# Adding x to the shared output inside the experts, and a reordered second attention, in a fused decoder layer pair

### What is the reference?

```python
x = x + L0_xattn(layernorm(x), ctx)
x = x + L0_ffn(layernorm(x))       # below
x = x + L1_xattn(layernorm(x), ctx, ctx)   # 16 heads of 16, softmax over 64 keys
x = x + L1_ffn(layernorm(x))       # int8 fake-quantised gate/up/down

def _L0_ffn_ref(x, Wg, W1, b1, W2, b2, Ws1, bs1, Ws2, bs2):
    top_vals, top_idx = jax.lax.top_k(xf @ Wg, 2)          # 8 experts, top 2
    top_w = jax.nn.softmax(top_vals, axis=-1)
    h = jax.nn.relu(jnp.einsum('td,edf->tef', xf, W1) + b1)
    sparse = jnp.einsum('te,tef,efd->td', combine, h, W2) + combine @ b2
    shared = jax.nn.relu(xf @ Ws1 + bs1) @ Ws2 + bs2       # every token
    return sparse + shared
```

### What was edited?

In the experts, the x of each shared tile is loaded into the output buffer (`load_add`, 256 KB, at the end of a step of SyncE's queue), VectorE adds the bias row to it (`bias_x`), and `output` adds the product to that instead of the bias alone; so y holds x plus the shared output. Attention 1 loads only that row, without GpSimd's `add_shared`; its normalised rows and all that follow come one step earlier in the programs. K's blocks of batches 1 to 3 are copied by DMA into cleared memory instead of being masked; the mask, wq and bq loads are issued by ScalarE; the addition of V's bias comes at VectorE's step 5; GpSimd's first steps are written out. The rounding of the later feed-forward weights comes two tiles later.

```diff
 # experts, sync
+            def load_add(i, four):
+                par = four % 2
+                if past(i, 2):
+                    sp.wait_ge(st_y[par], turns(i - 2, par))
+                sp.dma_start(y_out[:, par, :, :], d["x1"][bass.ds(i * SLOT, SLOT), :].rearrange("(k p) c -> p k c", p=P)
+                             ).then_inc(ld_add[par], 16)
...
-            LAG = 4
+            LAG, ADD = 4, 3
...
                 both(t, four)
                 if past(t, 1):
                     load_pieces(t - 1)
+                if not isinstance(t, int) or t >= ADD:
+                    load_add(t - ADD, (four - ADD) % 4)
...
                 both(t, t % 4)
+                if t < SHARED + ADD:
+                    load_add(t - ADD, (t - ADD) % 4)
 # experts, vector
+            def bias_x(i, four):
+                par = four % 2
+                if not shared_tile(i):
+                    return
+                dve.wait_ge(ld_add[par], turns(i, par))
+                nc.vector.tensor_tensor(y_out[:, par, :, :], y_out[:, par, :, :],
+                                        b2[:, 0:D].unsqueeze(1).to_broadcast([P, 2, D]), ALU.add).then_inc(biased, 1)
...
-                                                          scalar=UNSCALE, in1=b2[:, bass.ds(e * D, D)],
+                                                          scalar=UNSCALE,
+                                                          in1=y_out[:, par, r, :] if shared else b2[:, bass.ds(e * D, D)],
...
-            expert_steps(dve, [(2, split), (2, weights_low), (3, output)], {0: choose, 1: scale_b1, 3: place_first, 4: place_second,
-                          SHARED + 5: maxima(0), SHARED + 6: maxima(1), SHARED + 7: maxima_down, SHARED + 8: scales,
+            expert_steps(dve, [(2, split), (2, weights_low), (3, bias_x), (3, output)], {0: choose, 1: scale_b1, 3: place_first, 4: place_second,
+                          SHARED + 7: maxima(0), SHARED + 8: maxima(1), SHARED + 9: maxima_down, SHARED + 10: scales,
 # attention 1, sync
                 if i >= 2:
-                    sp.wait_ge(shared_added, i - 1)
-                sp.dma_start(xall[:, i, :], d["x1"][i * P:(i + 1) * P, :]).then_inc(ld_x[par], 16)
-                sp.dma_start(y_sh[:, par, :], d["y"][i * P:(i + 1) * P, :]).then_inc(ld_y[par], 16)
+                    sp.wait_ge(weighed, 2 * (i - 2) + 1)
+                sp.dma_start(xall[:, i, :], d["y"][i * P:(i + 1) * P, :]).then_inc(ld_x[par], 16)
+            def copy_blocks(heads):
...
+                    for h in heads:
+                        rows = slice(h * (D // H), (h + 1) * (D // H))
+                        sp.dma_start(KD[rows, 1:B, :, :, h * KEYS:(h + 1) * KEYS].rearrange("p b m n k -> p (b m n) k"),
+                                     pr["k16"][rows, 1:B, :, :, :].rearrange("p b m n k -> p (b m n) k")
+                                     ).then_inc(ps_["blocks"], 16)
-            run([(0, load)], {1: [load_params], 2: [load_late], 8: [turn_row], 9: [turn_weights]})
+            run([(0, load)], {3: [load_bv, load_late], 7: [copy_blocks(range(4))], 9: [copy_blocks(range(4, 8))],
+                              13: [turn_row], 14: [turn_weights]})
 # attention 1, tensor
-            run([(6, transpose_top), (4, transpose_x), (8, transpose_o), (5, query), (7, values), (5, rough), (8, project),
-                 (6, exact)])
+            run([(5, transpose_top), (3, transpose_x), (7, transpose_o), (4, query), (6, values), (4, rough), (7, project),
+                 (5, exact)])
 # attention 1, gpsimd
-            run([(0, gather), (1, add_shared), (4, add_bo), (9, power(mv2, rstd2, stats_out, rstd_out, xn4_done)),
-                 (2, power(mv, rstd, stats_in, rstd_in, xn_done))],
-                {4: [mask_low(0)], 11: [mask_low(1)], 19: [mask_low(2)], 27: [mask_low(3)]})
+            gather(0, 0)
+            gather(1, 1)
+            clear()
+            power_in(0, 0)
+            gather(2, 0)
+            power_in(1, 1)
+            mask_low(0)()
+            gather(3, 1)
+            run([(0, gather), (2, power_in), (8, power(mv2, rstd2, stats_out, rstd_out, xn4_done)),
+                 (4, add_bo)],
+                {4: [zero(1)], 5: [zero(2)], 6: [zero(3)]},
+                {gather: 4, power_in: 2})
 # attention 1, vector
-                {1: [masks_first], 14: [sigmoid], 10: [mask_high(1)], 18: [mask_high(2)], 26: [mask_high(3)]})
+                {3: [masks_first], 4: [mask_high(0)], 5: [values_first], 14: [sigmoid]})
```

More of the change, by code:

```diff
@@ L1053, in prepare_second @@
         "bqrow": sb("bqrow", [P, D]), "bq16": sb("bq16", [P, D], F16), "bv": sb("bv", [P, D]),
-        "k32": sb("k32", [P, DC, B * KEYS]), "k16": sb("k16", [P, 2, DC, B * KEYS], F16),
+        "k32": sb("k32", [P, DC, B * KEYS]), "k16": sb("k16", [P, B, DC, 2, KEYS], F16),
     }
-    names = ("kv_ready high_done low_done hi_masked lo_masked cleared v_done loaded late_loaded "
+    names = ("kv_ready blocks high_done low_done hi_masked lo_masked cleared v_done loaded late_loaded "
              "w_turned row_ready sig_ready")
@@ L1080, in attention_second @@
         KD, VD, wq16, wo, sel, bq16 = (pr[n] for n in ("KD", "VD", "wq16", "wo", "sel", "bq16"))
-        y_sh = sb("y_sh", [P, 2, D])
         y_exp = sb("y_exp", [P, 2, 2, D])
@@ L1107, in attention_second, with v_of, run @@
         ld_x = [sem(f"ld_x{k}") for k in range(2)]
-        ld_y = [sem(f"ld_y{k}") for k in range(2)]
         ld_e = [sem(f"ld_e{k}") for k in range(2)]
-        names = ("shared_added weighed stats_in rstd_in shift_in xn_done xT_ready x_hi x_lo q_ready q_hi q_lo "
+        names = ("weighed stats_in rstd_in shift_in xn_done xT_ready x_hi x_lo q_ready q_hi q_lo "
                  "s_ready top_done m_ready m_copied e_ready exp_done pv_ready inverted o_normal oT_ready o_copied w_ready "
                  "bo_added x_out stats_out rstd_out shift_out xn4_done")
-        (shared_added, weighed, stats_in, rstd_in, shift_in, xn_done, xT_ready, x_hi, x_lo, q_ready, q_hi, q_lo,
+        (weighed, stats_in, rstd_in, shift_in, xn_done, xT_ready, x_hi, x_lo, q_ready, q_hi, q_lo,
          s_ready, top_done, m_ready, m_copied, e_ready, exp_done, pv_ready, inverted, o_normal, oT_ready, o_copied, w_ready,
          bo_added, x_out, stats_out, rstd_out, shift_out, xn4_done) = (sem(n) for n in names.split())
+        def v_of(b):
+            return (psO, psW)[b // 2][:, b % 2 * D:(b % 2 + 1) * D]
         block = ctx.enter_context(nc.Block())
-        def run(stages, extra=None):
+        def run(stages, extra=None, done=None):
+            done = done or {}
             for t in range(NT + max(lag for lag, _ in stages)):
@@ L1124, in run @@
                 for lag, body in stages:
-                    if 0 <= t - lag < NT:
+                    if done.get(body, 0) <= t - lag < NT:
                         body(t - lag, (t - lag) % 2)
@@ L1129, in _, with load_bv @@
         def _(sp):
[L1130 to L1134, removed]
+            def load_bv():
+                sp.dma_start(pr["bv"][:, :], d["bv1"]).then_inc(ps_["late_loaded"], 16)
             def load(i, par):
                 if i >= 2:
-                    sp.wait_ge(shared_added, i - 1)
-                sp.dma_start(xall[:, i, :], d["x1"][i * P:(i + 1) * P, :]).then_inc(ld_x[par], 16)
-                sp.dma_start(y_sh[:, par, :], d["y"][i * P:(i + 1) * P, :]).then_inc(ld_y[par], 16)
+                    sp.wait_ge(weighed, 2 * (i - 2) + 1)
+                sp.dma_start(xall[:, i, :], d["y"][i * P:(i + 1) * P, :]).then_inc(ld_x[par], 16)
             def load_late():
@@ L1145, in load_late, with body @@
                 sp.dma_start(bo_row[:, :], d["bo"]).then_inc(ps_["late_loaded"], 16)
+            def copy_blocks(heads):
+                def body():
+                    sp.wait_ge(ps_["cleared"], B + 1)
+                    sp.wait_ge(ps_["high_done"], 3)
+                    sp.wait_ge(ps_["low_done"], 3)
+                    for h in heads:
[3 more added lines that the diff above has]
+                                     ).then_inc(ps_["blocks"], 16)
+                return body
             def turn_weights():
@@ L1152, in turn_row @@
                 sp.dma_start(drow[:, :], d["dsc"][0:1, :].to_broadcast([P, D])).then_inc(ps_["row_ready"], 16)
-            run([(0, load)], {1: [load_params], 2: [load_late], 8: [turn_row], 9: [turn_weights]})
+            run([(0, load)], {3: [load_bv, load_late], 7: [copy_blocks(range(4))], 9: [copy_blocks(range(4, 8))],
+                              13: [turn_row], 14: [turn_weights]})
+            sp.wait_ge(ps_["blocks"], 128)
             sp.wait_ge(ps_["row_ready"], 16)
@@ L1166, in _ @@
                 for m in range(DC):
-                    last = nc.tensor.matmul(psS[:, b * D:(b + 1) * D], ctx2[:, m, b, :], wv[:, m, :],
+                    last = nc.tensor.matmul(v_of(b), ctx2[:, m, b, :], wv[:, m, :],
                                             start=m == 0, stop=m == DC - 1)
@@ L1209, in rough @@
```

(110 more changed lines are left out.)

### What does the profiler show before the change?

How to read it: one execution, slowest core, us unless ns; L and a number is a source line. 1 busy time by engine, 2 the same in 40 slices (tenths; PEclk the granted TensorE clock), 3 DMA queues, 4 the chain that set the end, 5 groups by cost and what they waited for, 6 DMA issues and landing times. The chain is left out here.

```text
span 1175.3 us, 28508 instructions
## 1 busy us (share of the span) xinstructions
PE 1062.8 (90%) x9308; PEld 887.0 (75%) x9309; DVE 787.0 (67%) x1891; ACT 571.1 (49%) x1328; POOL 447.3 (38%) x555
## 2 busy tenths in 40 slices
PE   5789998889999989999999999997499999995957
PEld 4556776678888878888888888886389898982324
DVE  4788997588777546555445554453688889855858
ACT  4467776467766323533323333321245454535974
POOL 2458887138880000100000000002776767514656
PEclk9899999899999999999999999999599999997979
DMA  5169965248873442122211222123342222100004
GB/s 197 51 211 301 287 187 160 101 134 228 231 224 90 111 113 64 44 55 55 54 45 45 54 54 54 50 62 117 94 120 84 78 86 78 42 2 1 1 1 143
DMA packets 141533, 120.62 MB, mean 103 GB/s; under 512 B 73312, under 2 KB 129888, under 8 KB 141296
## 3 DMA queue, kind: packets, MB, share of 16 engines
q1 hardware_dynamic: 133104, 95.53, 29.1%
q0 software_dynamic: 7600, 22.20, 6.0%
q10 hardware_dynamic: 720, 1.47, 0.3%
HBM read 56.90 MB, written 46.73 MB: 88 GB/s over the span
## 5 line engine op out<-in xcount | busy, mean ns | idle before, releaser
L1820 ACT ACTIVATE e_h<-e_psH,e_b 128x256 f32<-128x256 f32 x440 | 184.1, 471 | 326.1 <-PE e_psH L1777 232.9
L1777 PE MATMUL e_psH<-eT,W_all 128*128 128x256 f16 x2640 | 303.6, 276 | 10.0 <-ACT e_h L1820 6.6
L1793 PE MATMUL e_psY<-W_all,e_h 128*128 (+1 forms) x2640 | 297.0, 273 | 0.0
L1777 PEld LDWEIGHTS e_psH<-eT,W_all 128*128 (+1 forms) x2640 | 260.7, 99 | 44.3 <-issue 7.8
L1793 PEld LDWEIGHTS e_psY<-W_all,e_h 128*128 128x128 f16 x2640 | 258.3, 98 | 29.9
L1950 DVE TENSOR_TENSOR e_h<-e_h 128x512 f16<-128x512 f32 x220 | 152.9, 695 | 7.6
L1948 DVE CAST e_h<-e_h 128x512 f16<-128x512 f32 x220 | 95.4, 434 | 78.7 <-ACT e_h L1820 75.0
L1959 DVE SCALAR_TENSOR_TENSOR e_y_out<-e_psY,e_b 128x256 f32<-128x256 f32 x110 | 41.4, 418 | 124.7 <-PE e_psY L1793 124.6
L1339 POOL MEMSET a_top<- 128x256 f32 x1 | 0.3, 311 | 313.7 <-POOLq L1523 313.7
L1357 POOL DMA_INDIRECT a_y_exp<-y_dram,pos x64 | 62.4, 976 | 59.1 <-DVE xall L1442 48.9
L1331 ACT ACTIVATE a_pT<-a_psE 128x1024 f32<-128x1024 f32 x32 | 32.8, 1025 | 101.3 <-PE a_psE L1243 101.3
(11 more groups left out here) (227 smaller groups left out, 1825.9 us busy)
## 6 DMA issues: line engine op xcount, KB each, us to landing
y_dram<-e_y_out SPq DMA_DIRECT2D x55, 256.0 KB, 2.3
xs_dram<-zero SPq DMA_DIRECT2D x32, 312.0 KB
stage<-in_w SPq DMA_DIRECT2D x18, 512.0 KB, 3.9
W_all<-in_w SPq DMA_DIRECT2D x16, 512.0 KB, 5.6
a_x_in<-in_x SPq DMA_DIRECT2D x32, 128.0 KB, 2.9
a_x_res<-in_x SPq DMA_DIRECT2D x32, 128.0 KB, 2.9
x_dram<-a_x_out SPq DMA_DIRECT2D x32, 128.0 KB, 3.7
xs_dram<-a_xs SPq DMA_DIRECT2D x32, 128.0 KB, 2.9
```

The costliest lines, as they stand in the source:

```text
L1777: last = nc.tensor.matmul(psH[u][:, k * SLOT:(k + 1) * SLOT], flatW[:, bass.ds(e * 4096 + ((m * 2 + wh) * 1024 + f * P), P)], xT[:, four, ...
L1793: last = nc.tensor.matmul(psY[par][:, r * D:(r + 1) * D], h16[:, par, hh, f * SLOT + r * P:f * SLOT + (r + 1) * P], flatW[:, bass.ds(e * 4 ...
L1820: nc.scalar.activation(h32[:, u % 2, k * SLOT:(k + 1) * SLOT], psH[u][:, k * SLOT:(k + 1) * SLOT], ACT.Relu, bias=b1[:, bass.ds(e * FC + 2 ...
```

### What were the times without the change?

| quantity | value |
|---|---|
| median of three runs | 1178.45 us (1175.54 to 1182.92) |
| profiled execution, its span | 1177.07 us, 1175.3 us |
| PE, DVE, ACT, POOL busy over the span | 90%, 67%, 49%, 38% |
| 250 to 350 us (shared tiles): PE, DVE busy, clock, DMA share | 98.70 us, 77.20 us, 0.98, 0.81 |
| 700 to 780 us (routed tiles): PE busy, clock | 80.00 us, 1.00 |
| 820 to 850 us (start of attention 1): PE busy | 0.49 + 2.35 + 6.90 us, clock 0.60, 0.50, 0.54 |
| 860 to 1040 us (attention 1): PE, DVE busy, clock | 173.21 us, 157.47 us, 1.00 |
| one 128x512 VectorE operation in the experts (L1950) | 0.695 us |

### What happened to the run time?

Run time went up by 9.9%.

The changed kernel took 1295.09 us (1292.12 to 1296.38, four runs), the one before 1178.68 us: a ratio of 1.0991, interval 1.0964 to 1.1018. The profiled execution's span is 1293.9 us, 118.6 us more than before.

What follows compares the result with a forecast made beforehand. TensorE set the shared tiles' pace; a closed loop through VectorE's wait for x was to replace it. From 1178 us, 40 us lost in the experts and 16 us gained in attention 1 gave 1202 us, range 1176 to 1222.

Steps and rivals of the forecast that it cites:

- one step less of lag: Attention 1, before the first exact scores: one of the listed causes of TensorE's idling in 39.6 us; no size of its own.
- The ring in the experts: Shared tiles: VectorE's split releases the load of x it then awaits; 3.4 us more per tile, 48 us over fourteen.
- a lead of 8 us: Experts: TensorE reads split rows about 8 us after they are ready, absorbing the first tiles; 40 us lost, not 48.
- its 10.5 us tile: Shared tiles before the change: TensorE sets the pace, one tile taking 10.5 us.
- 10 to 14 us earlier: Attention 1: first exact scores sooner, from 39.6 us with TensorE mostly idle after the experts' products.
- about 4 us to gain: Tiles of attention 1: TensorE busy 173 of 180 us; dropping three batches' masks and GpSimd's addition is worth about 4 us.
- the 16 us of the forecast: Attention 1: total gain from the earlier first exact scores and the tiles together, 16 us.
- The later roundings: Later feed-forward weights: the roundings cost nothing, being under TensorE's products.

### Why was the prediction wrong?

Forecast was 1202 us (1176 to 1222): the experts 40 us slower, attention 1 16 us faster. Measured was 1295.09 us against 1178.68 us before. The direction was right, the size was not, and attention 1 went the other way. Two closed rings of waits are the cause, each about half of the loss. In the experts, VectorE's split of a weight piece releases the load of x, for which VectorE then waits before it can go on to the next split: the stage lost 58.6 us, and issuing that load ahead of the piece, with nothing else changed, gave 50.5 us back. In attention 1, one step less of lag puts GpSimd's gathers and its reciprocal root into the same step as ScalarE's use of the root: a tile went from 6.37 to 8.31 us, and putting the old lags back alone gave 78.9 us. With both undone the kernel took 1166.09 us, 0.75% below the one before (interval 0.41 to 1.09%).

**The ring in the experts: right in its mechanism, its size too small.** The step said that x, issued behind its piece, would land about 4.5 us later and leave VectorE waiting at 14 tiles for nearly 4 us. It landed in 4.4 us (median of 250 to 410 us; up to 6.2), and VectorE waited 14 times, 60.3 us in all, 4.3 each. A tile was put at 13.9 us, 3.4 more than before; from the second piece's split (242.13 us) to the last (446.02 us) 14 tiles took 203.9 us, 14.56 each, against 143.8 us, 10.27 each, before. That is 60.1 us in place of the 48 that were forecast ahead of any lead.

**The failed step there: a lead of 8 us that was not there.** The forecast took 8 us off, because TensorE reads split hidden rows about 8 us after VectorE has them ready. In the kernel before that holds at a later tile (ready at 331.18 us, read at 339.44). At the first tiles VectorE is itself late from placing the routed rows: rows ready at 253.74 us are read at 255.60, a lead of 1.9 us. Its splits of pieces then come 9.0 to 9.4 us apart from 255 to 292 us, faster than TensorE's 10.5 us, which is VectorE catching up. The first waits for x (at 247.74 and 267.11 us in the changed kernel) fell into that stretch, and next to nothing was absorbed: of the 60.1 us, 58.6 show at the end of the experts. The forecast also took its 10.5 us tile for the whole stage, where 10.27 us was the mean.

**The step that failed most: one step less of lag was counted as a gain.** The forecast had the first exact scores of attention 1 come 10 to 14 us earlier, partly from that step, and looked at the tiles only as busy time, 173 of 180 us on TensorE, with about 4 us to gain. It did not walk the order of each engine. With the new lag, GpSimd's root of a tile stands behind two gathers of the same step (2.3 us, issued only when VectorE has weighed the rows of this step), ScalarE's shift, which needs the root, stands ahead of its copy of an earlier tile's attention output, and VectorE's low half of x waits for that copy before the rest of its step leads to the next weighing. At one tile of the trace this ring takes 8.77 us, longer than the 6.1 us that a tile takes where TensorE sets the pace. ScalarE waited 74.8 us for the root (15.7 before) and VectorE 64.3 us for ScalarE's copy (2.1 before). Two runs show it: with the root ahead of the gathers, and the lag kept, a tile took 7.15 us (the kernel 1251.74 us), and with the old lags 6.12 us (1216.16 us). The start suffers too: the first exact scores came 35.9 us after the experts' last products (39.9 before), 4.0 us sooner and not 10 to 14, and 31.3 us with the old lags; the first output row 52.1 us after them (53.0 before), and 43.7 us with the old lags. The shorter lag made the start longer, not shorter.

**What the forecast had right, and by luck.** With both rings opened attention 1 gains about the 16 us of the forecast: 9.1 us up to its first output row and 7.7 us over its tiles. That the sum fits is in part luck: 10 to 14 us and about 4 us were forecast, and part of the first was to come from the shorter lag, which is not there in this run. The gain comes from the rest of the change (no shared addition, no masks of three batches, parameters loaded by ScalarE's queue, the new order of the first steps). Which of them gives how much was not taken apart. The later roundings cost nothing that shows: with the load of x ahead of its piece, it is 418.2 us from the last split of a piece to the experts' last products, and was 420.9 us before.

**What is left of the loss in the experts.** With the load of x issued ahead of its piece the experts still end 5.7 us later than before. The trace shows where: the last tile whose x hangs on a piece still has its load behind the last piece, as SyncE's last steps with such loads kept the old order. VectorE waits 6.95 us for it (386.21 us), splits the last piece later by it, and TensorE stands for 8.4 us until that split; before the change it stood for 2.0 us at the same place. The bias addition slows VectorE's catching up (its first splits of pieces come 9.7 to 9.8 us apart, not 9.0 to 9.4), but TensorE is busy for all of 290 to 385 us in both kernels, so that costs no time there. This is read from the trace; no run moved that last load.

The Trainium skill, in DMA: Bandwidth & Descriptors, section Rules for kernel authors, advises to issue a DMA early and to wait for it late, so that its fixed cost overlaps with work. The runs agree: issued 7.8 us ahead of its use instead of right before it, the same load made VectorE wait once, 7.0 us, at the tile whose load still stood behind a piece, where the changed kernel waited 14 times, 60.3 us.

### What carries over to other kernels?

A load whose issue waits for an engine, and whose landing that same engine waits for in the same step, puts its whole latency into each step; issue it at a point of the queue that is released a step earlier, also in the last steps, where these are written out by themselves. Before a lag between engines is shortened, walk the ring through every engine's program order, from one step's first operation back to the next step's: if the sum of the operations and waits in it is over the pace of the busiest engine, the lag was what kept the ring open. A lead of one engine over another is to be read at the tile where the new wait begins, not at a later one.

### What was not expected of the hardware?

TensorE's granted clock fell with the waits, in stages that ran at 0.98 to 1.00 before: 0.90 and 0.88 in the shared tiles, 0.88 in attention 1 from 940 to 1040 us. At one tile TensorE stood for 1.43 us until 952.52 us, and from 954 to 956 us the clock was 0.50, the lower of its two levels (1.2 GHz); the same four output products took 1.50 us from 952.97 us and 1.02 us from 961.78 us, where the clock was 1.00. So a little of the longer ring is the slower clock. The Trainium skill, in TensorE: Matmul & The Clock Gate, section What's actually happening, has the throttled state as the default, which activity releases; the trace agrees, as the clock was 1.00 again from 900 to 1080 us with the old lags, where TensorE hardly waited.
